# A four-layer graph attention kernel: a ring of eight edge half-chunks in the later layers, and the epilogue one chunk later

**Profiler page.** How to read it: one execution, slowest core, us unless ns; L and a number is a source line. 1 busy time by engine, 2 the same in 40 slices (tenths; PEclk the granted TensorE clock), 3 DMA queues, 4 the chain that set the end, 5 groups by cost and what they waited for, 6 DMA issues and landing times.

```text
span 713.9 us, 20497 instructions
## 1 busy us (share of the span) xinstructions
PE 592.5 (83%) x8864; PEld 561.8 (79%) x8864; DVE 600.6 (84%) x1193; ACT 583.3 (82%) x664; POOL 58.6 (8%) x22
## 2 busy tenths in 40 slices
PE   3477988889698798989897798979897798989990
PEld 2477878779597698989897798979797798989890
DVE  2899998999969879888869789788869789898963
ACT  1788896896598898898799898888799898979870
POOL 0000003030100100202000100202000100202010
PEclk9799999999999999999999899999999899999995
DMA  5999999998761000000001010100001010100000
GB/s 129 411 408 408 358 339 369 328 367 287 261 184 31 1 28 6 31 3 28 5 2 31 2 31 2 31 2 26 7 2 31 2 31 2 45 3 17 2 17 17
DMA packets 40973, 76.51 MB, mean 107 GB/s; under 512 B 23088, under 2 KB 23088, under 8 KB 40880
## 3 DMA queue, kind: packets, MB, share of 16 engines
q1 hardware_dynamic: 40880, 75.18, 30.3%
HBM read 74.07 MB, written 1.09 MB: 105 GB/s over the span
## 4 chain that ended last, share of the span: by engine, by line
DVE 35%; PE 26%; ACT 16%; issue 10%; POOL 6%; DMA 4%; SPq 1%; POOLq 0%; DVEq 0%; ACTq 0%
PE ps L1019 21%; ACT steps L1112 14%; DVE edges L1442 7%; DVE edges L1431 7%; POOL small L679 6%; DVE mask L1269 5%; DVE sums L619 4%; DMA stage<-in_adjT_dram 4%; PE ps L1066 1%; DVE sums L635 1%; DVE small L656 1%; PE ps L921 1%; DVE sums L629 1%; PE ps L914 1%; DVE stage L1345 1%
## 5 line engine op out<-in xcount | busy, mean ns | idle before, releaser
L1019 PE MATMUL ps<-vals,edges 128*128 128x130 f16 x8192 | 530.1, 222 | 70.5 <-DVE edges L1431 29.8
L1019 PEld LDWEIGHTS ps<-vals,edges 128*128 128x128 fp8e4 x8192 | 500.5, 97 | 93.3 <-issue 31.5
L1112 ACT ACTIVATE steps<-srow,cols 128x1024 fp8e4<-128x1024 f32 x488 | 518.1, 1137 | 5.0 <-DVE edges L1442 5.0
L1431 DVE SCALAR_TENSOR_TENSOR edges<-steps,mask 128x512 uint32<-128x512 uint32 x256 | 175.5, 686 | 39.5 <-PE ps L1019 29.4
L1442 DVE TENSOR_TENSOR edges<-steps,mask 128x512 uint32<-128x512 uint32 x240 | 164.3, 685 | 11.6 <-PE ps L1019 10.9
L679 POOL TENSOR_TENSOR small<-small,halfneg 128x8 f32<-128x8 f32 x16 | 57.9, 3618 | 645.9 <-DVE small L672 645.9
L1269 DVE TENSOR_SCALAR mask<-mask 128x1024 uint8<-128x1024 int32 x82 | 55.7, 685 | 1.5 <-DMA mask<-in_adjT_dram 1.4
L619 DVE SCALAR_TENSOR_TENSOR sums<-ps,cols,sums 128x130 f32<-128x130 f32 x128 | 36.7, 343 | 2.2 <-ACT sums L607 2.2
L645 ACT ACTIVATE sums<-sums,pcur 128x512 f32<-128x512 f32 x16 | 11.7, 731 | 29.7 <-DVE sums L638 29.5
L1269 DVE TENSOR_SCALAR mask<-stage 128x1024 uint8<-128x1024 int32 x46 | 31.5, 686 | 5.1 <-DMA stage<-in_adjT_dram 5.0
L1084 ACT COPY proj<-ps 128x264 f32<-128x264 f32 x32 | 10.9, 378 | 26.4 <-PE ps L921 25.9
(11 more groups left out here) (84 smaller groups left out, 260.4 us busy)
## 6 DMA issues: line engine op xcount, KB each, us to landing
mask<-in_adjT_dram SPq DMA_DIRECT2D x82, 512.0 KB, 6.6
stage<-in_adjT_dram SPq DMA_DIRECT2D x46, 512.0 KB, 6.3
srow<-row_scratch SPq DMA_DIRECT2D x11, 512.0 KB, 4.8
x<-in_x_dram SPq DMA_DIRECT2D x4, 256.0 KB, 4.0
out_dram<-x SPq DMA_DIRECT2D x8, 128.0 KB, 2.1
row_scratch<-proj SPq DMA_DIRECT2D x11, 4.0 KB
wall<-in_W_dram SPq DMA_DIRECT2D x6, 16.0 KB, 2.1
sums<-in_a_dram SPq DMA_DIRECT2D x4, 0.5 KB, 2.0
```

The source lines that it names most:

```text
L1019: last = nc.tensor.matmul(sums, lhs, vals[:, t, part::2, :], start=t == 0 and b % 3 == 0, stop=t == NB - 1, skip_group_check=True)
L1112: last = nc.scalar.activation(m.steps[:, c % TRING, u, :], m.srow[:, g % 2, :], ACT.Relu, scale=-K, bias=d_column(g, last_layer)[:, t:t + ...
L1431: nc.vector.scalar_tensor_tensor(edges32[:, slot(g, c, 0, first)], steps32[:, tslot], EDGE_WORD, mask, ALU.bitwise_xor, ALU.bitwise_and).t ...
```

**Old kernel.**

- time, median of 3 runs: 717.0 us (714.15 to 718.77)
- profiled execution: own time, span: 715.71 us, 713.9 us
- mean granted TensorE clock: 0.955
- TensorE matmul busy: 592.5 us (83%)
- VectorE busy: 600.6 us (84%)
- ScalarE busy: 583.3 us (82%)
- chain that ended last, by engine: DVE 35%, PE 26%, ACT 16%, issue 10%

**Task.**

```python
def layer(x, adj, W, a, slope):          # one of L0 .. L3; L2 has no W and no elu
    Wh = x @ W
    e = (Wh @ a[:64, 0])[:, None] + (Wh @ a[64:, 0])[None, :]
    e = leaky_relu(e, slope)
    scores = where(adj > 0, e, -9e15)
    attention = softmax(scores, axis=1)
    return elu(attention @ Wh)

x = layernorm(x + layer(x, ...))          # four times
```

**Patch.** In the later layers the edge ring has eight half-chunks: four in the old tile, and four in the part of the staging memory that two of the four float32 value slots held. Only two value slots are left there, so values 3, 4 and 5 of a layer are made in its first group. Evacuation and combination come one chunk later in the later layers; the quotient and the exponential, and the whole epilogue of the first and last groups, come one chunk later too. Variance and normalization of the middle groups come one chunk earlier.

```diff
-QUOTIENT_AT, EXP_AT, ELU_AT, SQUARE_AT, VARIANCE_AT, NORM_AT = 2, 5, 5, 8, 8, 10
-QUOTIENT_SOON, EXP_SOON, ELU_SOON, SQUARE_SOON, VARIANCE_SOON, NORM_SOON = 1, 3, 2.5, 4, 4, 5
+QUOTIENT_AT, EXP_AT, ELU_AT, SQUARE_AT, VARIANCE_AT, NORM_AT = 3, 6, 5, 8, 7, 9
+QUOTIENT_SOON, EXP_SOON, ELU_SOON, SQUARE_SOON, VARIANCE_SOON, NORM_SOON = 2, 4, 3.5, 5, 5, 6
...
-    m.stage = sb("stage", [P, SRING, CT, GN], I32)
+    m.stage_all = sb("stage", [P, SRING * CT * GN + 16], I32)
+    m.stage = m.stage_all[:, 0:SRING * CT * GN].rearrange("p (a b n) -> p a b n", a=SRING, b=CT)
+    m.more_edges = m.stage_all[:, 2 * VT * 2 * F:].bitcast(FP8).rearrange("p (s u n) -> p s u n", s=ERING, u=CT)
...
         def slots(first):
-            return 2 if first else 4
+            return 2
...
-            return (g * len(HALVES[first]) + HALVES[first].index((c, part))) % ERING
+            return (g * len(HALVES[first]) + HALVES[first].index((c, part))) % (ERING if first else 2 * ERING)
+
+        def edge_tiles(n):
+
+            return m.edges[:, n, :, :] if n < ERING else m.more_edges[:, n - ERING, :, :]
...
                 here = HALVES[first]
-                back = g * len(here) + here.index((c, part)) - ERING
+                back = g * len(here) + here.index((c, part)) - (ERING if first else 2 * ERING)
+                if l == 1 and back < -ERING:
+                    back += ERING
+                elif l == 1 and back < 0:
+                    return
                 if back < 0 and first:
                     return
-                if back in (-4, -3):
+                if -2 * ERING <= back <= -3:
                     dve.wait_ge(edges_used, halves_before(l, first, 1) + back + 3)
...
-                if not first and at == 0:
+                if not first and at == 1:
                     evacuate(nc.vector.tensor_copy, dve, m, epi, k)
                     combine_sums(nc, dve, m, epi, k, w, us, (0,))
-                if not first and at in (0.5, 1):
-                    combine_sums(nc, dve, m, epi, k, w, us, (int(at * 2),))
+                if not first and at in (1.5, 2):
+                    combine_sums(nc, dve, m, epi, k, w, us, (int(at * 2) - 2,))
...
                             if c % 2 == 1 and (c + 1) // 2 < EARLY // VT:
                                 low_part(l, (c + 1) // 2, False)
-                            if c == 2:
-                                values(l, 5, False)
+                                if c <= 5:
+                                    values(l, (c + 1) // 2 + 2, False)
...
-                            if c in (VALUES_AT, VALUES_AT + 1):
+                            if c == VALUES_AT:
                                 for n in range(2):
-                                    values(l + 1, (c - VALUES_AT) * 2 + n, False)
+                                    values(l + 1, n, False)
                             if c == LOW_AT:
                                 low_part(l + 1, 0, False)
-                                values(l + 1, 4, False)
+                                values(l + 1, 2, False)
```

More of the change, by code:

```diff
@@ L201, in general @@
         prob = region(5, 2).rearrange("p (r i) -> p r i", r=2)
-        stage = m.stage[:].bitcast(F32).rearrange("p a t n -> p (a t) n")
+        stage = m.stage.bitcast(F32).rearrange("p a t n -> p (a t) n")
         diag = stage[:, 0:2, :]
@@ L754, in fast @@
         steps32 = m.steps[:].bitcast(U32)
-        edges32 = m.edges[:].bitcast(U32)
         mask32 = m.mask[:].bitcast(U32).rearrange("p g t h n -> p g t (h n)")
@@ L789, in values32 @@
         def values32(k, first):
-            flat = flat_sums if first else m.stage[:].bitcast(F32).rearrange("p a b n -> p (a b n)")
+            flat = flat_sums if first else m.stage.bitcast(F32).rearrange("p a b n -> p (a b n)")
             n = k % slots(first)
@@ L836, in slot, with edge_words @@
         def slot(g, c, part, first):
-            return (g * len(HALVES[first]) + HALVES[first].index((c, part))) % ERING
+            return (g * len(HALVES[first]) + HALVES[first].index((c, part))) % (ERING if first else 2 * ERING)
+        def edge_tiles(n):
+            return m.edges[:, n, :, :] if n < ERING else m.more_edges[:, n - ERING, :, :]
+        def edge_words(n):
+            return edge_tiles(n).bitcast(U32).rearrange("p u n -> p (u n)")
         def d_column(g, last_layer):
@@ L1017, in products @@
                                          start=False, stop=False, skip_group_check=True)
-                    lhs = m.edges[:, slot(g, c, 0 if whole else part, first), u, b * P:(b + 1) * P]
+                    lhs = edge_tiles(slot(g, c, 0 if whole else part, first))[:, u, b * P:(b + 1) * P]
                     last = nc.tensor.matmul(sums, lhs, vals[:, t, part::2, :],
@@ L1430, in positive_edges @@
                 mask = mask32[:, g, c * CT:(c + 1) * CT, :]
-                nc.vector.scalar_tensor_tensor(edges32[:, slot(g, c, 0, first)], steps32[:, tslot], EDGE_WORD, mask,
+                nc.vector.scalar_tensor_tensor(edge_words(slot(g, c, 0, first)), steps32[:, tslot], EDGE_WORD, mask,
                                                ALU.bitwise_xor, ALU.bitwise_and).then_inc(edges_ready, 1)
@@ L1441, in negative_edges @@
                     slot_free(l, g, c, first, 1)
-                    nc.vector.tensor_tensor(edges32[:, slot(g, c, 1, first)], steps32[:, tslot], mask, ALU.bitwise_and
+                    nc.vector.tensor_tensor(edge_words(slot(g, c, 1, first)), steps32[:, tslot], mask, ALU.bitwise_and
                                             ).then_inc(edges_ready, 1)
```

**Predicted.** In the three later layers no engine was taken as full: TensorE, VectorE and ScalarE wait for one another, for want of a buffer. The sum was 717 - 15 - 4 + 3 = 701 us, range 686 to 717.

**Outcome.** The edit cost 1.4% of the run time.

The changed kernel took 726.58 us in the median (724.76 to 733.2), against 716.33 us of the kernel before in the same comparison: a ratio of 1.0139, interval [1.0091, 1.0187]. It is slower by 1.4%, and the time lies outside the forecast range of 686 to 717 us, close to the 727 us named as the strongest way to the other side.

What follows compares the result with a forecast made beforehand.

Steps and rivals of the forecast that it cites:

- the strongest way to the other side: Layer start: later normalization and added values hold transposes 4 to 5 us longer per layer; edge waits become ScalarE waits; 727 us.
- The ring takes away most of the edge waits, 15 us.: Three later layers: with eight slots VectorE works up to four chunks ahead; some 5 of 6.5 us edge waits per layer go.
- Evacuating a chunk later leaves more edges in stock.: Later layers: TensorE has one more chunk of edges while VectorE combines and divides; counted within the 15 us of edge waits.
- ScalarE's wait for the quotient shrinks.: Later layers, before the exponential: ScalarE's 8.5 us wait shrinks; no separate gain, but lets ScalarE supply the deeper ring.
- A step less between the parts of the combination, 4 us.: Two groups per later layer: VectorE's 746 ns step for chunk 2 leaves the combination; about 1.5 us per layer, some 4 saved.
- Values three and four in the first group cost 3 us.: First group of a layer: their products put 1.7 us per layer ahead of the normalization; about 3 us lost over three layers.

**Why the prediction was wrong.**

The main cause of the slowdown is the later epilogue of the first and last groups of the layers: its normalization went from chunk 5 to chunk 6, while TensorE's transposes, which need it, stayed behind chunk 4, and the projections and copies that hang on them stayed too. Putting the new epilogue constants alone into the old kernel made it 1.0223 times as long [1.0159, 1.0287]. Putting the epilogue, with the evacuation, back to its old places in the changed kernel gave 0.9933 [0.9902, 0.9965] instead of 1.0139. Leaving the epilogue late but moving the transposes, projections and their copies one chunk along gave 0.9966 [0.993, 1.0002]. That it is the normalization among these constants is read from the traces and from this last run; no run moved it by itself, and none moved the transposes in the old kernel.

- **"The ring takes away most of the edge waits, 15 us."** The mechanism was right, the size was not. TensorE's edge waits in the three later layers fell from 12.1 to 0.7 us. The 15 us were most of three times the waits of one stretch, 6.5 us in 165 us, which had more than its share: three times that is 19.5 us, and the three layers had 12.1.
- **"Evacuating a chunk later leaves more edges in stock."** It did, and it was the part that made the ring work: with a ring of eight and the old evacuation TensorE still waited 14.0 us for edges. But it had a price that the sum lacked. TensorE's wait for the evacuation itself rose from 5.5 to 13.9 us, because VectorE first has one more chunk of edges to make. Edges and evacuation together went from 17.6 to 14.6 us, a gain of 3 us and not of 15. Nor did VectorE use all its waiting to work ahead: in the later layers its wait for an edge slot before positive edges went from 29.4 to 24.7 us.
- **"ScalarE's wait for the quotient shrinks."** Right: in the later layers it went from 29.5 to 25.3 us. As forecast it was no gain of its own. But no better supply came of it: VectorE's wait for steps before its positive edges rose from 2.2 to 11.8 us there.
- **"A step less between the parts of the combination, 4 us."** The wait for the combination went from 19.5 to 18.8 us; hardly anything of it is seen.
- **"Values three and four in the first group cost 3 us."** Alone they cost nothing that can be measured: 0.9972 [0.993, 1.0013]. (The forecast's own 1.7 us per layer make 5.1 us in three layers; that the sum took 3 has no reason given.) The prediction looked for the delay of the normalization in these values, and not in the constant that delays it.
- **The failed step is the normalization, which had only those 3 us in the sum.** The epilogue's later places cost some 15 us: the new constants alone made the old kernel 2.2% longer, and the changed kernel with the epilogue back, evacuation included, was 2.0% shorter. The transposes' wait rose from 10.8 to 16.7 us in the later layers, and the single longest one from 2.5 to 4.0 us. The named way to the other side, 727 us, had the transposes held longer at the start of a layer as its first half, and that half was right; the waits were not 4 to 5 us longer per layer, but 2, of which 1.4 at the start of the layer. Its second half, edge waits that turn into waits for ScalarE, did not reach TensorE, whose edge waits were down to 0.7 us. That the measured 726.58 us lie next to its 727 is therefore partly luck: it had the transposes' waits at more than twice their size, and neither the first layer nor the clock.
- **The first layer had no term in the sum.** The six constants hold there as well, and its ring has still four half-chunks. Its last group went from 51.3 to 57.9 us; with the old chunks in that layer alone the ratio fell from 1.0139 to 1.0029. The transposes wait there for 5.9 us instead of 3.5, ScalarE's copy of the row terms behind them for 10.0 instead of 6.4, and VectorE 4.3 us instead of 2.1 for steps that ScalarE could not start.
- **The clock was left out.** TensorE's matmuls took 7.8 us more of busy time for the same count, its idle time grew by 2.1 us, and the mean granted clock fell from 0.955 to 0.928. In the profiled executions the three kernels with all the late constants and the transposes left in place (the changed one, the new constants alone in the old kernel, and the changed one with the old evacuation) had 0.928 to 0.94, and the one with the ring and the old epilogue 0.955, so the lower clock is not the ring's. But the clock does not give the time by itself: the kernel with the transposes moved along had 0.942 and was not slow, its matmuls taking 592.9 us, and the one with the old epilogue chunks in the first layer alone had 0.926 to 0.940 and was 0.3% longer than the kernel before. No run took the clock away by itself; how much of the loss would be left without it stays open.

The page "Perfetto Trace Analysis" of the Trainium skill, section Optimization Strategy, has the reader find the gaps of the engine that limits, see which instruction releases each, and make that one start sooner or take less time. The runs agree: the gap before the transposes (16.7 us in the later layers) led to the normalization, and with the whole epilogue started sooner again the ratio went from 1.0139 to 0.9933. Letting the transposes come later, so that they no longer stood before it, brought it to 0.9966.

**What to carry to other kernels.**

When engines run fixed programs that are pinned to one another by chunk numbers, move all the ends of a chain together: a producer that goes one chunk later needs its consumers on the other engines to go one chunk later too. Then look at what stands behind them: in the first layer's last group the moved transposes and projections left 57.3 of 57.9 us. A deeper ring takes away the consumer's waits only if no fixed meeting point (here the evacuation at chunk 0) holds the producer closer to the consumer than the ring is deep: with the ring of eight TensorE waited 14.0 us for edges with that point at chunk 0 and 0.7 us with it at chunk 1. The consumer then arrives sooner at its next wait, and in time no kernel with the deeper ring was more than 0.7% faster than the one before; the fastest was one that kept the old meeting point. Constants that are shared by stages have to be priced in each stage, also in those that get none of the benefit.

**What the runs showed of the hardware.**

A longer single stop of TensorE was followed by more work at the lower clock. In the first layer's last group the changed kernel's TensorE stood 5.9 us before its transposes. Stretches of that group in the changed kernel (start and end, length, busy time of each engine with its instructions, granted clock, DMA share, GB/s):

```profile
192.00:198.00 6.00, 0.32 (x2) 0.32 (x3) 4.47 (x8) 0.74 (x1) 3.82 (x1) 0.61 0.81 266
198.00:202.00 4.00, 4.00 (x32) 3.93 (x31) 0.23 (x1) 2.26 (x3) 0.00 (x0) 0.50 0.45 151
202.00:212.00 10.00, 10.00 (x149) 9.88 (x147) 7.08 (x14) 9.90 (x13) 0.00 (x0) 0.92 0.58 186
```

The same stretches of the kernel before, where that wait was 3.5 us:

```profile
192.00:198.00 6.00, 2.75 (x18) 2.69 (x19) 4.48 (x8) 1.08 (x3) 2.47 (x1) 0.77 0.87 297
198.00:202.00 4.00, 4.00 (x67) 4.00 (x66) 2.12 (x5) 4.00 (x5) 0.00 (x0) 0.92 0.59 196
202.00:212.00 10.00, 10.00 (x153) 9.74 (x151) 7.19 (x13) 10.00 (x12) 0.00 (x0) 1.00 0.72 217
```

Busy for the whole 4 us from 198 us in both, TensorE did 32 matmuls at a granted clock of 0.50, its lower level of 1.2 GHz, and 67 at 0.92. The kernel before had been at the lower level too, only earlier and for a shorter time: read in stretches of 2 us it had 0.50 from 196 to 198 us, 0.84 in the next 2 us and 1.00 from 200 us on, where the changed kernel had 0.50 up to 202 us, 0.60 in the next 2 and 1.00 from 204 us on. After its stop of 3.5 us the kernel before worked about 3.4 us at the lower level (195.25 to 198.6 us), the changed one after 5.9 us about 5.9 us (197.7 to 203.6 us). At half the clock the 2.5 us more are an estimated 1.2 us lost, beside the 2.4 us by which the stop itself was longer. The page "TensorE: Matmul & The Clock Gate" of the Trainium skill, section What's actually happening, says that the throttled state is the default and that activity releases it; these rows agree, the changed kernel's clock being down after the stop and at 0.92 over the next 10 us of work. So the busy share of the whole run, 83% in both kernels, hides a difference that the clock beside it shows.
